# Unpacking 4-bit weights from 16-bit halves, with x rounded on ScalarE, in an attention and FFN kernel

## The chip, the cores and the metric

One NeuronCore of a Trainium2 chip runs the whole program. The metric is the device time of one execution in microseconds (us). Engines: PE is TensorE, DVE is VectorE, ACT is ScalarE, POOL is GpSimd, SP is SyncE, which here only issues DMAs.

## What is computed

`x` is 16 batches of 128x1024. First comes cross attention with a residual, on layer-normalised x, then an FFN on layer-normalised x whose three weight matrices are packed 4-bit values with a scale for each group of 64:

```
x = x + xattn(layernorm(x), ctx, ctx)            # 8 heads of 128, D = 128
msb = w >> 4 ; lsb = (w & 15 ^ 8) - 8            # one int32 holds one byte, so two signed nibbles
W1, W3, W2 = concat([msb, lsb], axis=1).reshape(-1, 64) * s[:, None]
a = y W1^T ; b = y W3^T ; out = x + (silu(a) * b) W2^T     # y = layernorm(x), hidden 2752
```

## The kernel before

**Stages.** The attention goes batch by batch (16 of them). In the same loop x is normalised for the FFN, two batches (a "pair") at a time. The FFN takes the batches in two halves of eight. For each half there is an *up* stage of 22 steps (NT; one step per 128 hidden columns, the last one half full) that makes a, b and h, and a *down* stage of 44 items (ITEMS), that multiplies h by W2. So the stages stand in this order: attention, up 0, down 0, up 1, down 1. The second half's x is loaded back, normalised and rounded during down 0 (pairs 4 to 7, `x_work`), and the first weights of up 1 are unpacked there too (`LATE`, `SCALE_AT`).

**Products.** Every fp32 operand is split into a high fp16 part and a low fp16 part, and each product takes three matmuls (high x high, high x low, low x high; L1033 to L1035 in up, L1152 to L1154 in down). In up, seven products stand for eight (a Strassen-like scheme): x and the two weight tiles are combined into seven blocks. A step has 7 x 4 x 3 = 84 matmuls with 512 columns, an item 24.

**The way of a weight tile.** SP loads a tile of packed words (`raw`). `unpack` on DVE (L1282 to L1322) clears the high bits, flips the nibbles' sign bits and packs two bytes' worth into one 32-bit word (L1292, L1295), then writes the upper nibbles (L1300, or L1309 and L1319 for the double tiles of W2, called duos) and the lower (L1302, or L1313) to `nat`, 16 bits each. SP has `nat` transposed by DMA into one of two `turned` buffers (L412). `scale` on DVE (L1342, in down L1373) makes (value - 8) x scale in `wf`. `nat` is one buffer: each unpack waits until the DMA transpose of the one before has landed (`w_turned`). For the seven blocks `wf` is then combined: DVE makes the sum and a difference (`combine_w`, L1357 and L1363), POOL two differences (`third_w` L612, `fourth_w` L616). `w_high` on ACT (L801) rounds each part to fp16, and `w_low` on POOL (L597) subtracts to get the low part. The parts are x (2 blocks), y0, y1 (1 each) and z (3 blocks). In down the same goes by L1373, L809 and L602.

**x.** `stats_2` on DVE (L1230), `rstd_2` on POOL, `norm_2` on ACT (L727) into `xc` (which is `wf`), `combine_x` on POOL (L571 to L576), `x_high` on DVE (L1280) and `x_low` on POOL (L581) in parts a, b, c, d, then `turn_x` on SP (L382), a DMA transpose. `load_pair` (L370) fetches a pair back in down 0. `load_acc` fetches the residual into which a down stage adds.

**Order.** Each engine runs a list written out by hand; the cross-engine order comes from semaphores alone. The DVE list of a step of up is: add_t3, add_c22 (L1394, L1399), scale of the next tile's second half (L1342), an unpack (call it unpack A), combine_w, add_c12 (L1403), make_h, add_c21, make_h (L1413, L1407), add_t2 (L1386), a second unpack (unpack B), h_low_0 (L1419), scale of the tile after (L1342). PE's first product of the next step (`p1`) waits for h_low_0.

## Time and profile before

| | us |
|---|---|
| median of 3 runs (lowest, highest) | 1662.34 (1659.55, 1666.85) |
| the profiled execution's own time | 1657.71 |
| its span | 1655.9 |
| PE busy | 1468.6 (89%) |
| DVE busy | 1194.3 (72%) |
| POOL busy | 768.7 (46%) |
| ACT busy | 466.1 (28%) |

The span is what the trace covers. PE's busy time counts overlapping matmuls of about 0.38 us that start 0.215 us apart, so it does not say how near PE is to its peak; starts and gaps do.

### The profile page before, as it was taken

Reading aid. Unit: us, or ns where it says so; the run is one execution under the profiler, and the core shown is the slowest. Engines: PE = TensorE matmul, PEld = TensorE weight load, DVE = VectorE, ACT = ScalarE, POOL = GpSimd, SP = SyncE. Lnnn points to the kernel's source line nnn. Section 1 sums busy time; section 2 is a strip of 40 time slices with the busy share of each in tenths; the row PEclk is TensorE's granted clock in tenths of the full one; section 3 lists DMA queues with packets and bytes.
Section 4 is the critical chain, followed back from the end, with each engine's and each line's share of the span. In section 5 each row is a group of like instructions: output and inputs, shape, how many; then the busy total and the mean of one; then the engine's idle time right before and its main releaser. Section 6 shows DMA issues by size and latency. Waiting matters only on the chain.

```text
span 1655.9 us, 19973 instructions
## 1 busy us (share of the span) xinstructions
PE 1468.6 (89%) x7105; PEld 728.2 (44%) x7105; DVE 1194.3 (72%) x1658; ACT 466.1 (28%) x842; POOL 768.7 (46%) x558
## 2 busy tenths in 40 slices
PE   8988877888998888998869698888899889999999
PEld 7877753333333333443324243333334334444443
DVE  5777768888888888577756558888888887544543
ACT  4655433333233333211101113333333332211110
POOL 2556545555555555265445335555555554222221
PEclk9998989999999999999989899999999999999999
DMA  4477834444444444276694854444444444365853
GB/s 138 160 193 174 191 103 109 103 103 102 98 99 102 103 102 106 63 185 142 141 232 102 163 140 102 102 103 102 103 100 102 102 102 97 103 120 106 200 104 93
DMA packets 361649, 202.74 MB, mean 122 GB/s; under 512 B 211826, under 2 KB 324174, under 8 KB 361550
## 3 DMA queue, kind: packets, MB, share of 16 engines
q1 hardware_dynamic: 257742, 133.02, 34.8%
q10 hardware_dynamic: 103808, 68.44, 16.7%
q8 instruction: 57, 0.93, 0.2%
q14 instruction: 42, 0.34, 0.1%
HBM read 135.34 MB, written 17.31 MB: 92 GB/s over the span
## 4 chain that ended last, share of the span: by engine, by line
PE 26%; DVE 25%; issue 21%; POOL 10%; DMA 7%; ACT 6%; SPq 5%; DVEq 0%; ACTq 0%; POOLq 0%
POOL w L597 7%; DVE raw L1292 5%; PE bank L1152 5%; PE bank L1153 5%; PE bank L1154 5%; DVE raw L1295 4%; DMA turned<-nat 4%; PE bank L1033 3%; PE bank L1034 3%; PE bank L1035 3%; ACT w L801 2%; SPq L382 2%; DVE tmp L1413 2%; DMA wf<-x_res 2%; ACT bank L825 2%
## 5 line engine op out<-in xcount | busy, mean ns | idle before, releaser
L1033 PE MATMUL bank<-xT,w 128*128 128x512 f16 x1208 | 465.8, 386 | 103.4 <-DVE hbuf L1419 84.5
L1034 PE MATMUL bank<-xT,w 128*128 128x512 f16 x1208 | 465.3, 385 | 0.0
L1035 PE MATMUL bank<-xT,w 128*128 128x512 f16 x1208 | 464.5, 384 | 0.0
L597 POOL TENSOR_TENSOR w<-wf,w 128x512 f16<-128x512 f32 (+2 forms) x174 | 334.2, 1922 | 250.5 <-ACT w L801 250.5
L801 ACT ACTIVATE w<-wf 128x512 f16<-128x512 f32 (+2 forms) x174 | 158.8, 936 | 575.6 <-PE bank L1035 332.6
L1152 PE MATMUL bank<-w,hbuf 128*128 128x512 f16 x672 | 259.4, 386 | 48.0 <-POOL w L602 47.8
L1153 PE MATMUL bank<-w,hbuf 128*128 128x512 f16 x672 | 259.2, 386 | 0.0
L1154 PE MATMUL bank<-w,hbuf 128*128 128x512 f16 x672 | 258.5, 385 | 0.0
L1033 PEld LDWEIGHTS bank<-xT,w 128*128 128x128 f16 x1208 | 119.2, 99 | 277.8 <-issue 120.4
L602 POOL TENSOR_TENSOR w<-w 128x512 f16<-128x512 f32 x88 | 105.9, 1203 | 239.3 <-ACT w L809 239.3
L1373 DVE SCALAR_TENSOR_TENSOR w<-turned,sc 128x512 f32<-128x512 int16 x88 | 106.6, 1211 | 141.3 <-POOL w L602 131.5
L1292 DVE SCALAR_TENSOR_TENSOR raw<-raw,consts 128x256 int32<-128x256 int32 (+1 forms) x130 | 178.7, 1375 | 34.3 <-DMA turned<-nat 34.2
L1035 PEld LDWEIGHTS bank<-xT,w 128*128 128x128 f16 x1208 | 119.8, 99 | 147.8 <-issue 9.1
L1034 PEld LDWEIGHTS bank<-xT,w 128*128 128x128 f16 x1208 | 119.5, 99 | 133.6 <-issue 7.1
L809 ACT ACTIVATE w<-w 128x512 f16<-128x512 f32 x88 | 55.4, 629 | 407.1 <-PE bank L1154 204.3
L1342 DVE SCALAR_TENSOR_TENSOR wf<-turned,sc 128x1024 f32<-128x1024 int16 x86 | 105.9, 1231 | 68.8 <-POOL w L597 44.7
L1152 PEld LDWEIGHTS bank<-w,hbuf 128*128 128x128 f16 x672 | 66.6, 99 | 134.9 <-POOL w L602 54.1
L1300 DVE SCALAR_TENSOR_TENSOR nat<-raw,consts 128x256 int32<-128x256 int32 x86 | 116.3, 1352 | 3.0
L1295 DVE SCALAR_TENSOR_TENSOR raw<-raw 128x256 int32<-128x256 int32 (+1 forms) x130 | 102.8, 791 | 4.5
L1154 PEld LDWEIGHTS bank<-w,hbuf 128*128 128x128 f16 x672 | 66.7, 99 | 82.2 <-issue 5.1
L1153 PEld LDWEIGHTS bank<-w,hbuf 128*128 128x128 f16 x672 | 66.6, 99 | 80.0 <-issue 4.1
L612 POOL TENSOR_TENSOR wf<-wf 128x512 f32<-128x512 f32 x42 | 57.7, 1374 | 87.7 <-DVE wf L1342 87.7
(121 smaller groups left out, 1631.5 us busy)
## 6 DMA issues: line engine op xcount, KB each, us to landing
sc<-s2T ACTq DMA_DIRECT2D x88, 256.0 KB, 4.2
raw<-in_L_ffn_w_dram SPq DMA_DIRECT2D x84, 256.0 KB, 3.0
sc<-s1T ACTq DMA_DIRECT2D x84, 256.0 KB, 4.5
sc<-s3T ACTq DMA_DIRECT2D x84, 256.0 KB, 3.9
hbuf<-in_x_dram SPq DMA_DIRECT2D x16, 512.0 KB, 4.7
hbuf<-in_ctx_dram SPq DMA_DIRECT2D x16, 512.0 KB, 5.6
x_res<-hbuf SPq DMA_DIRECT2D x16, 512.0 KB, 6.2
raw<-in_L_ffn_w_dram SPq DMA_DIRECT2D x40, 192.0 KB, 4.4
```

Of the source, the lines that this page charges most:

```text
L597: nc.gpsimd.tensor_tensor(w[:, :, 1, :], wf_part(part), w[:, :, 0, :], ALU.subtract).then_inc(s_lo[part], 1)
L801: nc.scalar.activation(w_part(n, part)[:, :, 0, :], wf_part(part), ACT.Copy).then_inc(s_hi[part], 1)
L1033: nc.tensor.matmul(dst, w_hi, x_hi, start=start, stop=False, skip_group_check=more)
L1034: nc.tensor.matmul(dst, w_hi, x_lo, start=False, stop=False, skip_group_check=more)
L1035: return nc.tensor.matmul(dst, w_lo, x_hi, start=False, stop=stop, skip_group_check=more)
L1152: nc.tensor.matmul(dst, h[:, 0, tok], w[:, 0, :], start=i == 0, stop=False)
L1153: nc.tensor.matmul(dst, h[:, 0, tok], w[:, 1, :], start=False, stop=False)
L1154: mm = nc.tensor.matmul(dst, h[:, 1, tok], w[:, 0, :], start=False, stop=False)
L1292: nc.vector.scalar_tensor_tensor(out=even, in0=even, scalar=0xFFFF, in1=flip, op0=ALU.bitwise_and, op1=ALU.bitwise_xor).then_inc(s_pack, 1)
L1295: nc.vector.scalar_tensor_tensor(out=even, in0=odd, scalar=16, in1=even, op0=ALU.logical_shift_left, op1=ALU.bitwise_xor).then_inc(s_pack, 1)
L1300: nc.vector.scalar_tensor_tensor(out=dst[:, :, 0, :], in0=even, scalar=4, in1=mask, op0=ALU.logical_shift_right, op1=ALU.bitwise_and)
L1373: nc.vector.scalar_tensor_tensor(out=w2f.rearrange("p (c r) -> p r c", r=4), in0=turned[:, g % 2, cols].rearrange("p (r c) -> p r c", r=4) ...
```

## The change

It has five parts. (1) `unpack` takes the low 16-bit half of every 32-bit word as a strided 16-bit operand: one `tensor_tensor` XOR on 512 (a duo: 640) 16-bit elements writes the packed result into the `turned` buffer that the tile will later be transposed into, and two ANDs (a duo: four ANDs and one shift) write `nat`. The upper nibble stays 16 times too large in single tiles; the scales (`winv_part`) and the offset of `scale` (`offset`, now a 128x1 operand where -8.0 was an immediate) make up for it. Since `turned` is written, unpack now also waits until the tile two before has been scaled (`s_w`). (2) In a step of up, unpack A stands ahead of `scale` on DVE, and the x part's `w_low` ahead of `third_w` on POOL. (3) `x_high` is on ACT. (4) In the attention the pairs are normalised at batches 2, 5, 8, 11 (before: 2, 5, 7, 9); the last pair's DMA transposes stand behind the loop over batches; `p6(0)` stands behind the last batch's `attend`. (5) In down 0 `load_pair` is issued an item earlier and used an item later, the residual loads are spread over more items, and the late weight tiles have other items.

```diff
-    FLIP = 0x00880088
-    MASK = 0x000F000F
+    FLIP, UPPER, LOWER, SHIFT = 0x00880088, 0x00F000F0, 0x000F000F, 4
...
-        NORM_AT = {2: 0, 5: 1, 7: 2, 9: 3}
-        LATE = {31: (NT, 0), 32: 2 * DUOS - 4, 35: (NT, 1), 36: 2 * DUOS - 3, 37: (NT + 1, 0), 38: 2 * DUOS - 2,
-                39: 2 * DUOS - 1, 40: (NT + 1, 1)}
-        SCALE_AT = {34: (NT, 0), 36: (NT, 1), 38: (NT + 1, 0), 42: (NT + 1, 1)}
+        NORM_AT = {2: 0, 5: 1, 8: 2, 11: 3}
+        def x_parts(b):
+            found = []
+            for at, pair in NORM_AT.items():
+                if b == at + 2:
+                    found += [(pair, part) for part in ("abcd" if pair == NP - 1 else "ab")]
+                if b == at + 3 and pair < NP - 1:
+                    found += [(pair, part) for part in "cd"]
+            return found
+        LATE = {32: (NT, 0), 34: 2 * DUOS - 4, 35: (NT, 1), 36: 2 * DUOS - 3, 37: (NT + 1, 0), 38: 2 * DUOS - 2,
+                40: 2 * DUOS - 1, 41: (NT + 1, 1)}
+        SCALE_AT = {35: (NT, 0), 37: (NT, 1), 39: (NT + 1, 0), 43: (NT + 1, 1)}
...
+        ACC_AT = {4: (0, 1), 5: (2, 3), 12: (4, 5), 13: (6, 7)}
...
             keep_residual(12)
+            for part in "abcd":
+                turn_x(NP - 1, part)
             keep_residual(13)
...
                         for p, at in x_work(k):
-                            if at == 0:
+                            if at == -1:
                                 load_pair(p)
-                            if 6 <= at <= 9:
-                                turn_x(p, "abcd"[at - 6])
+                            if 7 <= at <= 10:
+                                turn_x(p, "abcd"[at - 7])
...
             def step(n):
                 if not first(n):
                     w_low(n, "y0")
+                w_low(n + 1, "x")
                 if not is_end(n + 1):
                     third_w(n + 1)
-                w_low(n + 1, "x")
-                if not is_end(n + 1):
                     fourth_w(n + 1)
...
+            def x_high(p, part):
...
+                nc.scalar.activation(x16[:, j:j + count, 0, :], xc[:, j:j + count, :], ACT.Copy).then_inc(s_xhi[part], 1)
...
-                nc.vector.scalar_tensor_tensor(out=even, in0=even, scalar=0xFFFF, in1=flip, op0=ALU.bitwise_and,
-                                               op1=ALU.bitwise_xor).then_inc(s_pack, 1)
-                dve.wait_ge(s_pack, 2 * g + 1)
-                nc.vector.scalar_tensor_tensor(out=even, in0=odd, scalar=16, in1=even, op0=ALU.logical_shift_left,
-                                               op1=ALU.bitwise_xor).then_inc(s_pack, 1)
+                if g >= 2:
+                    dve.wait_ge(s_w, scalings[g - 2])
+                count = 10 * G if duo else K * G
+                packed = turned[:, g % 2, 0:count]
+                nc.vector.tensor_tensor(packed, rows.bitcast(i16)[:, 0:2 * count:2],
+                                        flip.bitcast(i16)[:, 0:1].to_broadcast([P, count]), ALU.bitwise_xor).then_inc(s_pack, 1)
...
-                    nc.vector.scalar_tensor_tensor(out=dst[:, :, 0, :], in0=even, scalar=4, in1=mask, op0=ALU.logical_shift_right,
-                                                   op1=ALU.bitwise_and)
-                    nc.vector.tensor_tensor(dst[:, :, 1, :], even, mask, ALU.bitwise_and).then_inc(s_unp, 1)
+                    for e, mask in enumerate((upper, lower)):
+                        last = nc.vector.tensor_tensor(dst[:, :, e, :], src, mask.unsqueeze(2).to_broadcast([P, K, G // 2]),
+                                                       ALU.bitwise_and)
...
-                nc.vector.scalar_tensor_tensor(out=w, in0=turned[:, g % 2], scalar=-8.0, in1=sc[:, g % 2, :],
+                nc.vector.scalar_tensor_tensor(out=w, in0=turned[:, g % 2], scalar=offset[:, 0:1], in1=sc[:, g % 2, :],
...
                     add_c22(n - 1)
+                unpack(place_of[(n + 2, 0)] if more else place_of[duo + 1])
                 if full and n != NT:
                     scale(n + 1, 1)
                 if first(n) and n > 0:
                     add_t2(n)
-                unpack(place_of[(n + 2, 0)] if more else place_of[duo + 1])
                 combine_w(n + 1)
```

DVE in a step of up, before: from unpack B through unpack A. Each row is an instruction with the semaphores that it waits for.

```order
L1292 SCALAR_TENSOR_TENSOR raw<-raw,consts 128x256 [waits w_turned0,raw_in1]
L1295 SCALAR_TENSOR_TENSOR raw<-raw 128x256 [waits s_pack]
L1300 SCALAR_TENSOR_TENSOR nat<-raw,consts 128x8x32 [waits s_pack]
L1302 TENSOR_TENSOR nat<-raw,consts 128x8x32
L1419 TENSOR_TENSOR hbuf<-bank,hbuf 128x512 [waits s_hhi0]
L1342 SCALAR_TENSOR_TENSOR wf<-turned,sc 128x1024 [waits s_lo_x,s_wz,sc_in0,w_turned0]
L1394 TENSOR_TENSOR tmp<-bank,tmp 128x512 [waits s_hlo1,s_p5]
L1399 TENSOR_TENSOR tmp<-bank,tmp 128x512 [waits s_t3,s_p7]
L1342 SCALAR_TENSOR_TENSOR wf<-turned,sc 128x1024 [waits s_lo_y0,s_lo_y1,sc_in1,w_turned1]
```

The same place in the changed kernel, as far as combine_w (L1374):

```order
L1308 TENSOR_TENSOR turned<-raw,consts 128x512 [waits s_w,w_turned0,raw_in1]
L1316 TENSOR_TENSOR nat<-turned,consts 128x8x32 [waits s_pack]
L1316 TENSOR_TENSOR nat<-turned,consts 128x8x32
L1436 TENSOR_TENSOR hbuf<-bank,hbuf 128x512 [waits s_hhi0]
L1359 SCALAR_TENSOR_TENSOR wf<-turned,offset,sc 128x1024 [waits s_lo_x,s_wz,sc_in0,w_turned0]
L1411 TENSOR_TENSOR tmp<-bank,tmp 128x512 [waits s_hlo1,s_p5]
L1416 TENSOR_TENSOR tmp<-bank,tmp 128x512 [waits s_t3,s_p7]
L1308 TENSOR_TENSOR turned<-raw,consts 128x512 [waits s_w,w_turned1,raw_in0]
L1316 TENSOR_TENSOR nat<-turned,consts 128x8x32 [waits s_pack]
L1316 TENSOR_TENSOR nat<-turned,consts 128x8x32
L1359 SCALAR_TENSOR_TENSOR wf<-turned,offset,sc 128x1024 [waits s_lo_y0,s_lo_y1,sc_in1,w_turned1]
L1374 TENSOR_TENSOR wf<-wf 128x512 [waits s_s3,s_w]
```

Unpack is one instruction shorter, and the second one (L1308 with w_turned1) now stands between add_c22 (L1416) and the scale whose end third_w waits for.

POOL in a step of up, before, from y0's w_low on:

```order
L597 TENSOR_TENSOR w<-wf,w 128x512 [waits s_hi_y0]
L612 TENSOR_TENSOR wf<-wf 128x512 [waits s_lo_z,s_w]
L597 TENSOR_TENSOR w<-wf,w 128x2x512 [waits s_hi_x]
L616 TENSOR_TENSOR wf<-wf 128x512 [waits s_s2]
L597 TENSOR_TENSOR w<-wf,w 128x512 [waits s_hi_y1]
```

and in the changed kernel, where w_low is L612, third_w L627 and fourth_w L631:

```order
L612 TENSOR_TENSOR w<-wf,w 128x512 [waits s_hi_y0]
L612 TENSOR_TENSOR w<-wf,w 128x2x512 [waits s_hi_x]
L627 TENSOR_TENSOR wf<-wf 128x512 [waits s_lo_z,s_w]
L631 TENSOR_TENSOR wf<-wf 128x512 [waits s_s2]
L612 TENSOR_TENSOR w<-wf,w 128x512 [waits s_hi_y1]
```

The x part (2x512) changed places with third_w.

SP in down 0 at items 6 to 9, before (L382 turns x, L412 turns weights, L370 loads the next pair):

```order
L382 DMA_TRANSPOSE xT<-w 128x16x128 [waits s_end1,s_xlo_a]
L412 DMA_TRANSPOSE turned<-nat 128x8x128 [waits s_w,s_unp]
L394 DMA raw<-in_L_ffn_w_dram 128x2x128 [waits s_unp]
L395 DMA raw<-in_L_ffn_w_dram 128x2x192
L382 DMA_TRANSPOSE xT<-w 128x16x128 [waits s_end1,s_xlo_b]
L382 DMA_TRANSPOSE xT<-w 128x16x128 [waits s_end1,s_xlo_c]
L370 DMA wf<-x_res 128x1024 [waits s_xlo_a,s_xlo_b,res_out1,res_out0]
```

and in the changed kernel (L397 turns x, L427 weights, L385 loads the pair):

```order
L397 DMA_TRANSPOSE xT<-w 128x16x128 [waits s_end1,s_xlo_a]
L385 DMA wf<-x_res 128x1024 [waits s_xlo_a,s_xlo_b,res_out1,res_out0]
L385 DMA wf<-x_res 128x1024
L397 DMA_TRANSPOSE xT<-w 128x16x128 [waits s_end1,s_xlo_b]
L427 DMA_TRANSPOSE turned<-nat 128x8x128 [waits s_w,s_unp]
```

The pair's load now stands behind one transpose of x and ahead of the other three.

## Rows read from the trace of the kernel before

**Rows 1.** Up 0, down 0, down 1: length; busy of PE, PEld, DVE, ACT, POOL; clock; DMA.

```profile
219.00:684.00 465.00, 406.72 (x1827) 179.06 (x1826) 373.54 (x431) 142.66 (x209) 241.57 (x149) 0.97 0.42 100
684.00:977.00 293.00, 245.77 (x1066) 105.63 (x1065) 196.19 (x284) 43.64 (x62) 133.95 (x96) 0.92 0.67 155
...
1418.00:1656.00 238.00, 233.47 (x1066) 103.83 (x1064) 107.26 (x207) 31.45 (x50) 52.26 (x45) 1.00 0.56 126
```

**Rows 2.** Timeline of DVE, two steps of up 0: start, duration, line.

```profile
395.62 3.28 DVE L1292 SCALAR_TENSOR_TENSOR raw<-raw,consts 128x256 int32<-128x256 int32 x1
...
405.05 1.23 DVE L1342 SCALAR_TENSOR_TENSOR wf<-turned,sc 128x1024 f32<-128x1024 int16 x1 [1.76 <-DMA turned<-nat]
...
406.65 1.38 DVE L1295 SCALAR_TENSOR_TENSOR raw<-raw 128x256 int32<-128x256 int32 x1
...
410.55 0.68 DVE L1357 TENSOR_TENSOR wf<-wf 128x512 f32<-128x512 f32 x1
...
411.94 0.69 DVE L1403 TENSOR_TENSOR bank<-bank,tmp 128x512 f32<-128x512 f32 x1
...
416.32 3.28 DVE L1292 SCALAR_TENSOR_TENSOR raw<-raw,consts 128x256 int32<-128x256 int32 x1
...
438.08 3.28 DVE L1292 SCALAR_TENSOR_TENSOR raw<-raw,consts 128x256 int32<-128x256 int32 x1
```

**Rows 3.** Timeline of POOL, the same step.

```profile
395.52 3.10 POOL L597 TENSOR_TENSOR w<-wf,w 128x1536 f16<-128x1536 f32 x1 [0.21 <-ACT w L801]
403.58 1.16 POOL L597 TENSOR_TENSOR w<-wf,w 128x512 f16<-128x512 f32 x1 [4.96 <-ACT w L801]
406.36 1.39 POOL L612 TENSOR_TENSOR wf<-wf 128x512 f32<-128x512 f32 x1 [1.62 <-DVE wf L1342]
407.71 2.30 POOL L597 TENSOR_TENSOR w<-wf,w 128x1024 f16<-128x1024 f32 x1
```

**Rows 4.** The chain of waits, the same two steps: start, duration, what.

```profile
400.19 4.84 DMA turned<-nat
...
423.66 0.43 PE bank L1034
```

**Rows 5.** Timeline of PE, the same step: what ended its idle time.

```profile
400.91 0.38 PE L1033 MATMUL bank<-xT,w 128*128 128x512 f16 x1 [2.30 <-DVE hbuf L1419]
```

**Rows 6.** Groups of DVE instructions by line and form: count | busy, mean ns | idle before.

```profile
L1302 DVE TENSOR_TENSOR nat<-raw,consts 128x256 int32<-128x256 int32 x86 | 38.6, 448 | 0.0
L1357 DVE TENSOR_TENSOR wf<-wf 128x512 f32<-128x512 f32 x42 | 28.5, 679 | 0.0
L1373 DVE SCALAR_TENSOR_TENSOR w<-turned,sc 128x512 f32<-128x512 int16 x88 | 106.6, 1211 | 141.3 <-POOL w L602 131.5 <-DMA sc<-s2T 5.6 <-DMA turned<-nat 4.1
L1280 DVE CAST w<-wf 128x1024 f16<-128x1024 f32 x24 | 30.3, 1274 | 1.2 <-POOL wf L576 1.2
L1267 DVE SCALAR_TENSOR_TENSOR hbuf<-bank,bo_col,hbuf 128x512 f32<-128x512 f32 x32 | 22.7, 744 | 7.5 <-PE bank L1022 7.0 <-issue 0.3
L1240 DVE SCALAR_TENSOR_TENSOR hbuf<-bank,hbuf 128x512 f32<-128x512 f32 x32 | 20.6, 682 | 1.7 <-PE bank L976 1.7
```

**Rows 7.** Line L1302 by itself: duration in ns, least, median and greatest.

```profile
L1302 DVE TENSOR_TENSOR nat<-raw,consts x86: 410/416/2336, 148.4 to 1376.0; 128x256 int32<-128x256 int32 x86
```

**Rows 8.** Who waited for whom, whole span: total us, times, longest.

```profile
PE bank L1152 <- POOL w L602: 47.8, 10, 15.3
...
DVE stats L1230 <- DMA wf<-x_res: 28.5, 4, 13.4
...
PE bank L961 <- DVE hbuf L1267: 17.5, 7, 4.9
...
ACT wf L727 <- POOL w L581: 15.5, 2, 8.0
```

**Rows 9.** Timeline of SP's queue near the end of down 0: three transposes of x.

```profile
909.99 12.16 SPq L382 DMA_TRANSPOSE xT<-w  x3
```

**Rows 10.** Timeline of POOL in the attention: the first of combine_x's three operations.

```profile
166.13 2.35 POOL L571 TENSOR_TENSOR wf<-wf 128x1024 f32<-128x1024 f32 x1
```

171 lines of the change are left out of this document (88 added, 83 removed).

## The prediction

> **What bounds the kernel now.** I read the stages first. PE's clock is at 0.92 to 1.00 of full speed in them, so at the upper of its two levels (2.4 GHz) but for short spells [rows 1]. Down 1 takes 238 us, with PE busy for 233.5 of it: there PE is the bound and nothing on DVE can help. Down 0 does the same 44 items in 293 us: 55 us are lost there [rows 1]. Up 0 is 465 us; in it DVE is the fullest engine after PE.
>
> Next, one step of up, on DVE. Unpack B starts at 395.62 and again at 416.32: a step is 20.70. The first instruction of unpack B takes 3.28, one of unpack A 1.38 [rows 2], where the same kind of work on 256 elements takes 0.41 [rows 7]. POOL shows why: z's w_low runs from 395.52 to 398.62, and unpack B's first instruction ends 0.28 behind it; third_w and x's w_low do the same to unpack A [rows 3]. A DVE instruction with both inputs in SBUF that starts while POOL works is held until POOL's instruction ends. PE waits 2.30 for h_low_0 (L1419), which stands behind unpack B [rows 5]. So the loop that sets the step is DVE's own list plus one wait of 1.76 for the transpose of unpack B's result, 4.84 from issue to landing [rows 2, 4]. This makes up the 20.70: unpack B up to the transpose's issue 4.57, the transpose 4.86 (in it DVE does L1419 to L1399 and waits 1.76), scale and unpack A 5.50 (405.05 to 410.55), combine_w 1.39, L1403 to the next unpack B 4.38 [rows 2, 4]. PE alone would need 20.70 - 2.30 = 18.4.
>
> In the whole span's waits, PE waited 47.8 for the low part of W2, in 10 places, the longest 15.3, and DVE waited 28.5 for the pair loaded back (7.1 each), the longest 13.4 [rows 8]. In the attention PE waited 17.5 for DVE's residual and ACT twice, 15.5 in all, to normalise a pair into a buffer that POOL still read [rows 8].
>
> **The unpack itself.** Two `scalar_tensor_tensor` on 256 elements become one XOR on 512. Its price is not in the trace. The nearest row is L1357, a `tensor_tensor` with 512 elements and two SBUF inputs, 0.68. The lower bound is 0.41 (L1302, half the elements: two per cycle), the upper 1.08, the usual time of L1373, whose 512 elements are strided and whose mean with holds is 1.21 [rows 6, 7]. I take 0.68: L1302 already reads every other word and shows no charge for it. A free unpack is then 0.68 + 0.38 + 0.41, about 1.5, against 1.7. A duo has six instructions where it had seven, and an XOR of 640 elements; I cost it at nothing, since in down PE covers it (DVE is busy 107 of 238 in down 1 [rows 1]). Without that cover it is within 0.41 either way, the price of a narrow instruction, for each of 44.
>
> **Is it still held?** All the new instructions have two SBUF inputs. L1302 is already a plain `tensor_tensor`, 0.41 when free and 2.34 at most, when POOL was at work [rows 7]. So I charge the hold in full. The Trainium skill (SBUF — State Buffer, Who interferes with whom) says that a VectorE instruction with two SBUF inputs contends with a GpSimd instruction that reads SBUF; by that rule, and by the row, changing the opcode saves no hold. Without any hold the step would sink to PE's 18.4, rival 3 below.
>
> **The step of up, laid out anew**, unpack B's start = 0. POOL's z starts at -0.10 as now, since both hang on the same make_h; it ends at 3.0. The XOR, held, ends at 3.0 + 0.28 + 0.27 = 3.55; with two ANDs, which overlap a little, the transpose is issued at 4.39 (now 4.57), and what follows on DVE is 0.2 earlier too. It lands at 4.39 + 4.86 = 9.25. On POOL y0's w_low moves up by the same 0.2, from 7.96 (403.58) to 7.76 [rows 3], and x's, no longer behind third_w, starts at 8.9 and holds DVE's second operand to 11.2. Unpack A, now in front of scale, can start at 9.25 and is held to 11.2; XOR to 11.75, scale at 12.45, to 13.7. Only now can third_w run, 13.75 to 15.0, and combine_w waits for it: L1357 at 15.2, where it now starts at 410.55 - 395.62 = 14.93 [rows 2]. Before, third_w was hidden behind unpack A; now DVE stands idle for it. combine_w and the rest (5.77) end the step at 20.96: 0.26 longer. To this comes the offset, now an operand: L1267 with such an operand takes 0.744, L1240 without 0.682 [rows 6], so 0.06 twice a step (once through x's w_low, once directly). Together +0.38 a step; some 37 of the 42 steps run in this rhythm: **+14 us**.
>
> **x_high to ACT.** 24 wide and 8 narrow instructions leave DVE, the wide ones 1.27 each with their holds [rows 6], half of them in the attention. There they stand in the loop DVE, residual, PE, where PE waited 17.5 [rows 8]; without them, and with the scales of the first tile loaded a batch earlier, I count 11 of those gone. The pairs at 8 and 11 take away ACT's two waits of 15.5 together; PE felt some 10 of that, and 2 more as slower clock after them. Against it: on ACT x_high b stands before the next batch's exponentials and waits for combine_x, whose first operation takes 2.35 and the other two half the width each, about 4.9 [rows 10]. Between nothing and 5 a pair, I take 3, for four pairs 12; and the last pair's four transposes now come last, 2. Net 23 - 14 = **-9** (bounds -20 to +3). The hand-over to up 0, with p6 behind attend, lets the last residual through earlier: **-2**.
>
> **Down 0.** The pair load stands ahead of the next transpose and the use one item later: an item is 5.2 (238 / 44 is 5.4 with the ends [rows 1]), so each load has some 8 more, against waits of 7.1 in the mean [rows 8]. Of PE's 47.8 I put 29 down to it: the longest, 15.3, and two of about 7, the size of DVE's wait [rows 8]. I count 25 of these 29 gone. The moved order has its price on SP's queue: the transposes of x (three took 12.16 to issue [rows 9]) now fall between the late weight tiles, and unpack of a late duo stands one item before its use. Eight late unpacks wait in turn for `nat`, each a transpose (4.84) and its own 1.5 to 2.3; over ten items that is 55 against PE's 52, so of the 19 that are left of the 47.8 most stay lost, and I count 2 as saved: net **-27** (bounds -36 to -15). The residual loads move too, off the pairs' loads; counted in that.
>
> **Sum** against the profiled execution's own time: 1657.7 + 14 - 9 - 2 - 27 = 1633.7, so **1634 us**. The median of the runs shown is 1662.3, 4.6 above that execution; their spread covers it, and I do not add it. About 0.5%, 8 us, is what a measurement of this kernel can tell from no change.
>
> **Rivals.**
> 1. *The XOR runs at two elements per cycle* (0.41): both unpacks and what hangs on them 0.27 shorter, 0.54 a step, 20 in all: 1614. For it: 16-bit operands. Against: its input steps over every other halfword. The Trainium skill (VectorE: DVE Perf Modes, Mode 2×_1P) wants 16-bit tensors with step ±1 for that rate; by that rule the sum stays 1634. 12%.
> 2. *The strided XOR is slow*, 1.08 as L1373: 0.80 more a step, 30 in all: 1664, no change. Against it stands L1302's stride. 6%.
> 3. *The unpacks are not held*: up to 20.7 + 0.4 - 18.4 = 2.7 a step, 99 in all: 1535. Against it stands 2.34 in rows 7. 5%.
> 4. *The order in down 0 gives nothing back*, as SP's transposes are as late as before and the late tiles starve PE: -5 in place of -27: 1656, no change. For it: rows 9. 10%.
> 5. *Slower: PE's wait ahead of p1 and p2 grows until its clock falls in each step.* PE is idle 2.7 a step and would be idle for 3.1. The step that starts at 416.32 ran 21.77, not 20.70 [rows 2]: in it matmuls stand 0.43 apart [rows 4], twice the usual 0.215, the lower level (1.2 GHz), behind this wait of 2.30. Five steps of the 37 are like it. A step would have two such places, 2.1 ahead of p1 and 0.8 ahead of p2, 1.05 to pay at each fall. With one and a half falls in each of the 32 others that is +50: 1684. It decides from one fall in each of them (+34) on; fewer leave the time within 0.5%. Against it: the same wait mostly left the clock alone. 10%.
>
> **How the numbers follow.** Forecast 57%, rivals as given. Faster by over 0.5%: forecast, 1 and 3, 0.74; within: 2 and 4, 0.16; slower: 5, 0.10. The forecast's own bounds, attention -20 to +3 and down 0 -36 to -15, move it between about 1614 and 1658. The range that holds the time 8 times in 10 is 1600 to 1664: it takes in rivals 1, 2 and 4 and leaves 3 and 5 out.
>
> **What would show it.** Steps of up at 21.1, with DVE idle for third_w ahead of combine_w, and both XORs at up to 3.6 while POOL works, 0.68 when free. ACT's waits for POOL L581 gone, a new one for combine_x. DVE's wait for the pair under 8 in all, PE's waits for the low part of W2 some 20. Wrong if up steps are shorter than now, if the XOR's free time is not near 0.68, or if down 0 is still over 280.

## The result, and the profile after

The changed kernel takes **1591.6 us** (median of 4 runs, 1590.4 to 1592.8) against 1660.9 for the kernel before on the same chip (4 runs, 1655.4 to 1666.9): a ratio of 0.958, 95% interval 0.955 to 0.962. The forecast was 1634, the range 1600 to 1664. The direction was right and the size was not: the time fell by 69 us by the medians, and by 65 in the profiled executions, where 24 were forecast. The result lies below the range.

Where it went is read off one instruction that runs once per step of up, 21 times in each half: `add_t2` on DVE (L1386 before, L1403 after). The times between its starts in the timeline of DVE cut both executions at the same places:

| us | to the first add_t2 | first step | 18 steps of up 0 | last step | down 0 | up 1 | span |
|---|---|---|---|---|---|---|---|
| before | 234.5 | 36.7 | 374.6 | 23.6 | 312.6 | 421.9 | 1655.9 |
| after | 221.5 | 30.3 | 369.4 | 20.8 | 281.6 | 415.3 | 1591.0 |
| difference | -13.0 | -6.4 | -5.2 | -2.8 | -31.0 | -6.6 | -64.9 |

"Down 0" here reaches from the last add_t2 of the first half to the first of the second, so it is a little more than the stage. Down 1 is unchanged (238 in both). Of up 1's 6.6, its 18 middle steps have 2.8 (373.4 to 370.6), its first step 2.2 and its last 1.6. The stages in the changed kernel, with the columns of [rows 1] (up 0, down 0, down 1):

```profile
206.00:666.00 460.00, 411.15 (x1865) 182.64 (x1864) 368.17 (x398) 147.20 (x216) 245.41 (x151) 0.98 0.43 101
666.00:935.00 269.00, 250.44 (x1092) 106.86 (x1090) 198.54 (x248) 59.93 (x78) 133.38 (x98) 0.96 0.78 180
1353.00:1591.00 238.00, 233.47 (x1066) 103.83 (x1064) 111.28 (x187) 31.45 (x50) 52.20 (x45) 1.00 0.60 126
```

Down 0 is 269 for 293, its clock 0.96 for 0.92. Who waited for whom in the whole span of the changed kernel (total us, times, longest), for [rows 8]:

```profile
DVE wf L1374 <- POOL wf L627: 59.7, 40, 1.8
DVE turned L1308 <- DMA turned<-nat: 31.3, 21, 3.5
PE bank L1177 <- POOL w L617: 16.3, 11, 3.8
PE bank L1058 <- DVE hbuf L1436: 75.9, 38, 2.9
DVE stats L1255 <- DMA wf<-x_res: 8.8, 4, 2.8
```

The wait of combine_w for third_w is there, 1.5 in each step, as forecast. PE's wait for W2's low part is 16.3 where some 20 were forecast, the pair's 8.8 where under 8 was. The groups of DVE (count | busy, mean ns | idle before), for [rows 6, 7]:

```profile
L1308 DVE TENSOR_TENSOR turned<-raw,consts 128x512 int16<-128x512 int16 x86 | 184.3, 2143 | 22.7 <-DMA turned<-nat 22.0 <-DVE w L1390 0.5
L1316 DVE TENSOR_TENSOR nat<-turned,consts 128x256 int32<-128x256 int32 x172 | 156.0, 947 | 3.0
L1359 DVE SCALAR_TENSOR_TENSOR wf<-turned,offset,sc 128x1024 f32<-128x1024 int16 x86 | 110.4, 1285 | 3.7 <-DMA turned<-nat 2.2 <-POOL wf L631 1.5
```

The XOR's mean of 2.14 is mostly hold; its least is 0.67, so the price taken, 0.68, was right. Now two steps of up 0, timeline of DVE (start, duration, line; in brackets the idle time before and what ended it):

```profile
375.77 3.56 DVE L1308 TENSOR_TENSOR turned<-raw,consts 128x512 int16<-128x512 int16 x1
385.04 2.35 DVE L1308 TENSOR_TENSOR turned<-raw,consts 128x512 int16<-128x512 int16 x1 [1.73 <-DMA turned<-nat]
387.42 0.76 DVE L1316 TENSOR_TENSOR nat<-turned,consts 128x256 int32<-128x256 int32 x2
388.10 1.28 DVE L1359 SCALAR_TENSOR_TENSOR wf<-turned,offset,sc 128x1024 f32<-128x1024 int16 x1
390.86 0.69 DVE L1374 TENSOR_TENSOR wf<-wf 128x512 f32<-128x512 f32 x1 [1.48 <-POOL wf L627]
...
396.63 3.55 DVE L1308 TENSOR_TENSOR turned<-raw,consts 128x512 int16<-128x512 int16 x1
404.16 0.69 DVE L1308 TENSOR_TENSOR turned<-raw,consts 128x512 int16<-128x512 int16 x1
404.89 3.53 DVE L1316 TENSOR_TENSOR nat<-turned,consts 128x256 int32<-128x256 int32 x2
408.34 1.27 DVE L1359 SCALAR_TENSOR_TENSOR wf<-turned,offset,sc 128x1024 f32<-128x1024 int16 x1
411.09 0.69 DVE L1374 TENSOR_TENSOR wf<-wf 128x512 f32<-128x512 f32 x1 [1.48 <-POOL wf L627]
...
416.86 3.56 DVE L1308 TENSOR_TENSOR turned<-raw,consts 128x512 int16<-128x512 int16 x1
```

There are **two kinds of step**. The first is 20.86 long (375.77 to 396.63) and is the one that the prediction laid out: unpack A's XOR starts 9.27 into it (forecast 9.25), waits for the transpose, is held by POOL, and combine_w starts at 15.09 (forecast 15.2). The second is 20.23 long (396.63 to 416.86). In it DVE never waits for the transpose: unpack A's XOR starts at 7.53, runs free in 0.69, and its ANDs are held instead. Of the 18 middle steps 12 are of the second kind; every third is of the first, two of these 21.6 long, with a spell of lower clock (the granted clock is 0.92 from 252.0 to 273.6 us, one of the two, and 1.00 in the step behind it).

The kernel before had the second kind too, next to the step that the prediction read. DVE (first three rows), then POOL:

```profile
416.32 3.28 DVE L1292 SCALAR_TENSOR_TENSOR raw<-raw,consts 128x256 int32<-128x256 int32 x1
425.64 1.23 DVE L1342 SCALAR_TENSOR_TENSOR wf<-turned,sc 128x1024 f32<-128x1024 int16 x1 [1.65 <-POOL w L597]
431.13 0.68 DVE L1357 TENSOR_TENSOR wf<-wf 128x512 f32<-128x512 f32 x1
...
424.28 1.15 POOL L597 TENSOR_TENSOR w<-wf,w 128x512 f16<-128x512 f32 x1 [4.96 <-ACT w L801]
```

Here scale waits for POOL's w_low of y0 (424.28 to 425.43), not for a transfer. (That this step is 21.77 long comes later in it, from a spell of lower clock: 0.92 granted from 416.3 to 438.1 us.) The waits of DVE in the kernel before, between 250 and 650 us (total, times, longest), say how often each:

```profile
DVE wf L1342 <- POOL w L597: 21.5, 13, 1.7
DVE wf L1342 <- DMA turned<-nat: 11.0, 6, 2.0
```

and the transposes of weights, L412, between 250 and 660 us (duration of the issue in ns, least, median, greatest):

```profile
L412 SPq DMA_TRANSPOSE turned<-nat x39: 1232/1232/1339, 256.4 to 651.7; - x39
...
DMA to landing us min/median/max: 3.0/3.1/5.0
```

The transpose lands after **3.1** us in the median; 4.84 was one of the late ones.

### The profile page after: what moved, and what is told of

It reads as the page before. It is cut to its first block, busy times and chain, and to the rows that moved or that the text cites. A ratio compares the mean times of both kernels' runs of the same rounds, so it can differ in the third digit from the quotient of the medians.

```text
span 1591.0 us, 19851 instructions
## 1 busy us (share of the span) xinstructions
PE 1454.4 (91%) x7105; PEld 721.6 (45%) x7105; DVE 1163.5 (73%) x1501; ACT 494.9 (31%) x874; POOL 763.6 (48%) x560
## 4 chain that ended last, share of the span: by engine, by line
DVE 44%; PE 27%; issue 9%; DMA 7%; POOL 5%; SPq 4%; ACT 4%; DVEq 1%; ACTq 0%; POOLq 0%
DVE turned L1308 12%; DVE nat L1316 7%; PE bank L1177 5%; DMA turned<-nat 5%; PE bank L1179 5%; PE bank L1178 5%; DVE wf L1359 4%; PE bank L1058 3%; PE bank L1059 3%; POOL wf L627 3%; PE bank L1060 3%; DVE w L1390 2%; DVE bank L1430 2%; DVE tmp L1430 2%; ACT hbuf L714 2%
## 5 line engine op out<-in xcount | busy, mean ns | idle before, releaser
L612 POOL TENSOR_TENSOR w<-wf,w 128x512 f16<-128x512 f32 (+2 forms) x174 | 340.0, 1963 | 237.3 <-ACT w L823 237.3
L1177 PE MATMUL bank<-w,hbuf 128*128 128x512 f16 x672 | 257.7, 383 | 16.4 <-POOL w L617 16.3
L1308 DVE TENSOR_TENSOR turned<-raw,consts 128x512 int16<-128x512 int16 (+1 forms) x130 | 229.5, 1766 | 37.0 <-DMA turned<-nat 31.3
L1390 DVE SCALAR_TENSOR_TENSOR w<-turned,sc 128x512 f32<-128x512 int16 x88 | 118.6, 1348 | 139.9 <-POOL w L617 132.6
L1316 DVE TENSOR_TENSOR nat<-turned,consts 128x256 int32<-128x256 int32 x172 | 156.0, 947 | 3.0
L1359 DVE SCALAR_TENSOR_TENSOR wf<-turned,offset,sc 128x1024 f32<-128x1024 int16 x86 | 110.4, 1285 | 3.7 <-DMA turned<-nat 2.2
L627 POOL TENSOR_TENSOR wf<-wf 128x512 f32<-128x512 f32 x42 | 53.7, 1278 | 80.4 <-DVE wf L1359 80.4
L631 POOL TENSOR_TENSOR wf<-wf 128x512 f32<-128x512 f32 x42 | 53.6, 1276 | 72.7 <-DVE wf L1380 72.7
```

The lines of the kernel that those rows point to most:

```text
L612: nc.gpsimd.tensor_tensor(w[:, :, 1, :], wf_part(part), w[:, :, 0, :], ALU.subtract).then_inc(s_lo[part], 1)
L1177: nc.tensor.matmul(dst, h[:, 0, tok], w[:, 0, :], start=i == 0, stop=False)
L1308: nc.vector.tensor_tensor(packed, rows.bitcast(i16)[:, 0:2 * count:2], flip.bitcast(i16)[:, 0:1].to_broadcast([P, count]), ALU.bitwise_xor ...
L1316: last = nc.vector.tensor_tensor(dst[:, :, e, :], src, mask.unsqueeze(2).to_broadcast([P, K, G // 2]), ALU.bitwise_and)
L1359: nc.vector.scalar_tensor_tensor(out=w, in0=turned[:, g % 2], scalar=offset[:, 0:1], in1=sc[:, g % 2, :], op0=ALU.add, op1=ALU.mult).then_ ...
L1390: nc.vector.scalar_tensor_tensor(out=w2f.rearrange("p (c r) -> p r c", r=4), in0=turned[:, g % 2, cols].rearrange("p (r c) -> p r c", r=4) ...
```

## The experiments

All are ratios to the kernel before, run beside it. The cuts of the table above, for each kernel's profiled execution:

| kernel | median | ratio (95%) | to add_t2 | first | 18 steps | last | down 0 | up 1 |
|---|---|---|---|---|---|---|---|---|
| e1 order only | 1656.1 | 0.997 (0.996-0.999) | 235.3 | 33.8 | 375.0 | 20.7 | 314.9 | 422.0 |
| e2 all but order | 1595.3 | 0.962 (0.959-0.964) | 222.5 | 30.5 | 369.5 | 20.8 | 280.6 | 416.4 |
| e6 pairs only | 1635.7 | 0.986 (0.984-0.988) | 237.3 | 36.5 | 373.8 | 20.7 | 290.8 | 421.3 |
| e16 all but pairs | 1620.1 | 0.975 (0.972-0.977) | 222.8 | 30.3 | 369.6 | 20.8 | 308.9 | 417.4 |
| e3 x_high on DVE | 1598.3 | 0.963 (0.960-0.966) | 227.7 | 30.3 | 368.8 | 20.8 | 282.6 | 414.2 |
| e5 old pair table | 1610.7 | 0.971 (0.969-0.973) | 240.3 | 30.3 | 369.5 | 20.8 | 281.5 | 415.3 |
| e4 h_low_0 first | 1565.8 | 0.944 (0.941-0.946) | 221.8 | 30.3 | 359.8 | 18.6 | 282.7 | 402.3 |
| e7 short z | 1524.1 | 0.918 (0.916-0.920) | 222.5 | 30.8 | 337.2 | 18.9 | 280.8 | 379.9 |
| e9 e4, old order | 1564.0 | 0.943 (0.940-0.945) | 223.2 | 30.5 | 357.0 | 18.6 | 282.7 | 401.0 |
| e8 e4, third_w on DVE | 1541.7 | 0.930 (0.928-0.932) | 220.4 | 29.0 | 348.0 | 18.6 | 283.5 | 388.9 |
| e12 e8, fourth_w too | 1585.8 | 0.955 (0.953-0.958) | 217.6 | 29.2 | 370.5 | 18.9 | 280.4 | 412.1 |
| e14 e8, z split | 1534.9 | 0.925 (0.923-0.927) | 220.9 | 29.5 | 345.7 | 18.5 | 282.4 | 386.8 |
| e17 e14, c12 first | 1533.8 | 0.924 (0.922-0.927) | 217.8 | 29.1 | 344.2 | 19.7 | 279.9 | 386.8 |
| e18 e14, c12 mid | 1526.8 | 0.920 (0.918-0.923) | 221.4 | 29.4 | 340.7 | 19.7 | 278.4 | 382.6 |
| e20 e17, early scales | 1538.8 | 0.927 (0.924-0.929) | 224.6 | 30.3 | 343.7 | 19.7 | 282.0 | 387.4 |
| e19 early scales | 1614.2 | 0.973 (0.970-0.975) | 220.3 | 30.3 | 380.1 | 20.8 | 280.2 | 422.9 |

Two executions of the same code differ too: up to the first add_t2 it is 220.3 to 223.2 in the seven kernels that don't edit the changed kernel there, and 234.5 to 237.3 in the three that don't edit the kernel before; down 0 is 280.2 to 282.7 in the first seven but e16. Differences of 3 in these columns say nothing. In the column up to the first add_t2 it can be more: e17 and e20, the same there, have 217.8 and 224.6, and are 6.7 apart already at their first load of scales (171.75 and 178.46).

The last step of up 0 is 20.7 in e1 and in e6, which have no edit in common; before, it was 23.6 in the one execution profiled. So its 2.8 is not put down to the change. The same goes for the 1.6 of up 1's last step, which is 22.4 before and in e1, but 20.7 in e6.

### Order or unpack: e1 and e2

e1 is the kernel before with this (and, on POOL, `w_low(n + 1, "x")` ahead of `third_w`); e2 is the changed kernel with both undone.

```diff
+                unpack(place_of[(n + 2, 0)] if more else place_of[duo + 1])
                 if full and n != NT:
                     scale(n + 1, 1)
                 if first(n) and n > 0:
                     add_t2(n)
-                unpack(place_of[(n + 2, 0)] if more else place_of[duo + 1])
                 combine_w(n + 1)
```

> The kernel before with one part of the change: in a step of up, unpack A stands ahead of scale on DVE, and x's w_low ahead of third_w on POOL. Unpack code, attention and down 0 are as before. Theory 1 (the steps in which the transpose lands after 3.1 us wait for POOL's w_low of y0 ahead of scale, 1.65, and unpack A now fills that wait): up's steps fall by 0.2 to 0.5 in the mean, 8 to 16 us in all, about 1650. Theory 2 (the order costs 0.26 a step, as predicted, and it is the new unpack that made up's steps shorter): 8 to 12 us slower, about 1672.

> The changed kernel with the order in a step of up put back: scale ahead of unpack A on DVE, third_w ahead of x's w_low on POOL. Theory 1 (the order fills a wait): 8 to 16 us slower than the changed kernel, about 1603, with DVE waiting for w_low of y0 ahead of scale again. Theory 2 (the new unpack shortened the steps, the order costs): up to 10 us faster than the changed kernel, about 1581.

With the kernel before and the changed one this makes two parts by two. The 18 steps take 374.6 before, 375.0 with the order alone, 369.5 with the unpack alone and 369.4 with both; in up 1 it is 373.4, 374.3, 370.2 and 370.6. **The new unpack gives 5.1 or 5.6 in up 0 and 3.2 or 3.7 in up 1; the order gives nothing in the mean**. A part of this is the number of steps with a spell of lower clock, about 1 longer each (3, 2, 1 and 2 in up 0). By kind of step: an undisturbed step with the early landing is 20.6 before, 20.45 with the order, 20.4 with the unpack, 20.2 with both; one with the late landing 20.7, 21.1, 20.5, 20.9. So on undisturbed steps, two early to one late, the unpack is worth about 0.2 a step. The order gains 0.15 to 0.2 where y0's w_low was waited for, and loses 0.3 to 0.4 where the transfer is late. At two to one that is about even.

Neither theory holds for e1: it is 4.6 us faster by the medians, not 8 to 16, and not slower. In its profiled execution the first step is 2.9 shorter (36.7 to 33.8); e2, though, has the first step of the changed kernel but for 0.2 (30.5, 30.3), so the order gives that only while the rest is old. Neither holds for e2 either: it is 3.7 us above the changed kernel, in another comparison with the intervals touching, and as good as equal in all cuts but up 1 (416.4, 415.3).

### Down 0: e6 and e16

e6 is the kernel before with the pairs of down 0 loaded one item earlier and used one item later; e16 the changed kernel with just that undone. The edit, shown for SP:

```diff
-            return [(NP + r, k - 1 - 8 * r) for r in range(NP) if 0 <= k - 1 - 8 * r <= 9]
+            return [(NP + r, k - 1 - 8 * r) for r in range(NP) if -1 <= k - 1 - 8 * r <= 10]
...
-                            if at == 0:
+                            if at == -1:
                                 load_pair(p)
-                            if 6 <= at <= 9:
-                                turn_x(p, "abcd"[at - 6])
+                            if 7 <= at <= 10:
+                                turn_x(p, "abcd"[at - 7])
```

> The kernel before with one part of the change: in down 0 each pair is loaded one item earlier and used one item later than before, while the late weight tiles stay where they were. Theory 1 (of down 0's 31 us most are the wait for the pair loaded back): down 0 falls by 20 to 28 us, about 1637. Rival (the late weight tiles' new places, with the earlier residual loads, bring half or more): 5 to 15 us, about 1650.

> The changed kernel with the pairs of down 0 loaded and used at their old items; the late weight tiles and residual loads stay as changed. Theory 1 (the pair's earlier load gives 22 of down 0's 31, as it did alone): 18 to 26 us slower than the changed kernel, about 1613. Rival (the two parts overlap, each would have given most of it alone): 5 to 12 us slower, about 1600.

The pair's part takes 21.8 off down 0 when it comes first (312.6 to 290.8), 27.3 when it comes last (308.9 to 281.6). All else together takes 3.7 when it comes first and 9.2 when it comes last; both are to be seen beside the 3 by which the same code varies. Theory 1 of both stands, e16 with 28.5 us by the medians a little beyond its 18 to 26. The waits in e6 from 640 to 990 us suggest why the rest then counts for more: the pair's is 5.4 where it was 28.5, and DVE waits for transposes instead, 41.7 in 13 places (24.8 in 8 before). With the late tiles' new places this is 8.7 in 5 in the changed kernel, and 6.9 in 4 in e16, where the pairs are at their old items; the new unpack and the moved residual loads are in both as well. In e6:

```profile
DVE stats L1230 <- DMA wf<-x_res: 5.4, 2, 3.8
DVE raw L1292 <- DMA turned<-nat: 41.7, 13, 9.4
PE bank L1152 <- POOL w L602: 29.4, 13, 10.3
```

and in e16:

```profile
PE bank L1177 <- POOL w L617: 43.6, 9, 13.2
```

That last wait, PE's for the low part of W2 between 680 and 990 us, is 47.1 before, 29.4 with the pair's part, 43.6 with all else and 14.7 with both.

### The attention: e3 and e5

e3 moves `x_high` back to DVE, e5 undoes the table of pairs; each leaves the rest as changed.

```diff
-        NORM_AT = {2: 0, 5: 1, 8: 2, 11: 3}
+        NORM_AT = {2: 0, 5: 1, 7: 2, 9: 3}
...
-            for part in "abcd":
-                turn_x(NP - 1, part)
```

> The changed kernel with x_high back on DVE, in the attention and in down 0; the table of pairs, the hand-over and all else as changed. Theory 1 (x_high on DVE stands in the attention's loop DVE, residual, PE, and its move gives most of what the attention gained): the first step of up starts 8 to 15 us later, about 1602 in all; down 0 the same within 3 us, as PE covers it. Rival (the other table of pairs, with the last pair's turns behind the loop, or the hand-over gave it): within 3 us of the changed kernel.

> The changed kernel with the pairs normalised at batches 2, 5, 7 and 9 again and the last pair's transposes inside the loop; x_high stays on ACT. Theory 1 (the late pairs take away ACT's two waits for POOL, 15.5 together, of which PE felt some 10): 7 to 12 us slower than the changed kernel, about 1600. Rival (x_high's move alone did it): within 3 us.

To the first add_t2 it is 221.5 with both, 227.7 without x_high's move, 240.3 without the table, 234.5 without either; this last is the kernel before, which lacks the other edits of the hand-over as well. The table, with those edits, is worth 6.8 on top of the old x_high (234.5 to 227.7), but 18.8 once x_high is on ACT. The difference of 12 is clear of the spread of 7; the single values of x_high's move are not: on the old table it costs 5.8, on the new one it gains 6.2. e3 is 6.8 us above the changed kernel by the medians, with the intervals touching, under the 8 to 15 of its theory 1 and over the 3 of the rival. e5 is 19 us above, where 7 to 12 were expected. Its waits from 60 to 236 us fit this (PE, then ACT): ACT's two waits for POOL are back, and now x_high stands behind them in ACT's list; PE waits for ACT, 16.5, where it waited 4.7 before.

```profile
PE bank L1034 <- ACT hbuf L702: 16.5, 5, 6.2
...
ACT wf L735 <- POOL w L593: 15.6, 2, 8.1
```

### What holds up: e4, e7, e9

e4 puts an instruction with a PSUM operand into the time in which unpack B is held:

```diff
+                if not first(n):
+                    h_low_0(n - 1)
                 if more:
                     unpack(place_of[duo if is_end(n + 2) else (n + 2, 1)])
-                if not first(n):
-                    h_low_0(n - 1)
```

> The changed kernel with h_low_0 ahead of unpack B on DVE. h_low_0 has an operand in PSUM and isn't held by POOL; unpack B would start about 0.7 later, but its first instruction is held by POOL's z to the same end. Theory 1 (DVE's own list, hold included, sets the step): the 0.7 disappear in the hold, 0.5 to 0.7 a step less, 20 to 26 us faster than the changed kernel, about 1568. Rival (what sets the step is the chain from hbuf to p1 on PE, or z's w_low itself waits for what h_low_0 makes): no change within 5 us, or slower.

e7 covers one block of three with z's w_low, from the third tile of each half on. It leaves out the low parts of the other two blocks, so its products lack them:

```diff
+                if part == "z" and 2 <= n % NT:
+                    w, f = w[:, 0:1], f[:, 0:1]
```

> The changed kernel with POOL's w_low of z over one block of three from the third tile of each half on (the low parts of the other two are left out, the product leaves that out of its values). POOL's instruction is then 1.1 long in place of 3.1. Theory 1 (POOL's hold on unpack B is part of what sets the step): the XOR of unpack B takes 0.7 to 1.6 in place of 3.56 and the step falls by 1.9 at most, until PE's own 18.4 bounds it: 1.5 to 1.9 a step, 50 to 65 us, about 1530. Rival (the transpose's landing or POOL's later list takes the hold's place): under 0.7 a step, 1565 or more.

Both theories 1 stand: 26 us faster and 67 us faster than the changed kernel by the medians (forecast 20 to 26 and 50 to 65, so e7 is 2 beyond). In e4 the steps are 20.0, all alike, as every transpose in up 0 now lands within 3.3. So the 26 have two sources: a step with the early landing is only 0.24 shorter (20.24 to 20.0), because DVE now waits 0.6 for the transpose in each step, and every third step is 0.87 shorter (20.86), as its late landing is gone. DVE and, in the last row, POOL in e4:

```profile
413.02 0.69 DVE L1436 TENSOR_TENSOR hbuf<-bank,hbuf 128x512 f16<-128x512 f32 x1 [0.27 <-ACT hbuf L872]
413.63 2.60 DVE L1308 TENSOR_TENSOR turned<-raw,consts 128x512 int16<-128x512 int16 x1
...
412.58 3.10 POOL L612 TENSOR_TENSOR w<-wf,w 128x1536 f16<-128x1536 f32 x1 [0.21 <-ACT w L823]
```

L1436 starts while POOL works and takes 0.69, as ever: it isn't held. The XOR behind it ends at 416.23, 0.55 behind POOL, as it did when it started 0.6 earlier. The Trainium skill (SBUF — State Buffer, Who interferes with whom) says that a VectorE instruction with at most one SBUF input, outside the modes that use both port pairs, does not contend with GpSimd; this trace agrees, 0.69 beside POOL's 3.10. In e7 the XOR takes 1.61 and again ends 0.55 behind POOL, and the step is 18.6 (every third 18.9), near PE's own as the prediction had it (18.4). DVE and POOL in e7:

```profile
403.84 1.61 DVE L1310 TENSOR_TENSOR turned<-raw,consts 128x512 int16<-128x512 int16 x1
...
403.75 1.15 POOL L614 TENSOR_TENSOR w<-wf,w 128x512 f16<-128x512 f32 x1 [0.21 <-ACT w L825]
```

> The changed kernel with h_low_0 ahead of unpack B, and with the order in up put back (scale ahead of unpack A, third_w ahead of x's w_low). Theory (with 0.7 more slack at the transpose's landing the new order's idle time for third_w, 1.47 a step, is what costs; the old order waits for w_low of y0 instead, 1.65 less the 0.7): within 0.3 a step of the same kernel with the new order (1566), so 1560 to 1578. Rival (third_w is hidden behind unpack A and nothing takes its place): 1 a step less, 1530.

e9 (e4 with both lists back in the old order) took 1564.0, e4 1565.8, with steps of 19.8 and 20.0. The theory stands: the order makes next to no difference here either.

### Toward a better kernel: e8, e12, e14, e17, e18

e8 builds on e4; POOL's third_w goes, and combine_w begins with

```diff
                     dve.wait_ge(s_w, scaled((n, 1)))
+                    after(dve, s_lo["z"], k - 1)
+                    nc.vector.tensor_tensor(wf[:, 4, :], wf[:, 0, :], wf[:, 2, :], ALU.subtract).then_inc(s_s3, 1)
                     dve.wait_ge(s_s3, k)
```

> The changed kernel with h_low_0 ahead of unpack B (as in the run that took 1566) and third_w computed by DVE, in front of the first operation of combine_w, so that DVE no longer waits 1.47 for POOL there. It costs DVE 0.68 to 0.75. Theory (DVE's list with its waits sets the step of 20.0): 0.7 to 0.8 a step less, 19.2 to 19.3, about 1536. Rival (DVE then waits for another: the scales, ACT or PE): under 0.3 a step, 1555 or more.

24 us faster than e4, steps of 19.3: the theory's number. The instruction costs 0.69 on DVE and takes a wait of 1.47 away.

e12 does the same with fourth_w (`wf[:, 6, :]`, behind combine_w's last operation).

> The kernel that took 1542 (h_low_0 ahead of unpack B, third_w on DVE), with fourth_w on DVE too, behind combine_w. It adds 0.7 to DVE's list and ends what z's w_low waits for earlier. Theory (z's w_low starts by ACT's cast of z, which stands behind h's cast, so an earlier fourth_w buys nothing): 0.7 a step slower, about 1569. Rival (the cast of z goes first and z's hold ends earlier): 1542 or less.

It is slower by 44, more than either expected. In e12 (timeline; first two rows DVE, then POOL and PE):

```profile
406.41 1.50 DVE L1365 TENSOR_TENSOR wf<-wf 128x512 f32<-128x512 f32 x1
407.95 0.69 DVE L1367 TENSOR_TENSOR wf<-wf 128x512 f32<-128x512 f32 x1
...
406.21 1.16 POOL L612 TENSOR_TENSOR w<-wf,w 128x512 f16<-128x512 f32 x1 [3.23 <-ACT w L806]
...
410.51 0.39 PE L1041 MATMUL bank<-xT,w 128*128 128x512 f16 x1 [2.52 <-ACT tmp L822]
```

With fourth_w gone from POOL, w_low of y1 starts earlier, in time to hold combine_w's second operation (1.50 for 0.69). The added instruction and the new hold make 1.5, all ahead of the silu, and PE waits 2.52 where it waited 0.99 in e8. The steps alternate between 20.0 or 20.1 and 20.9; why is open.

e14 splits z's w_low on POOL (three instructions of 512 in place of one of 1536) on top of e8:

```diff
+                if part == "z":
+                    for j in range(2):
+                        nc.gpsimd.tensor_tensor(w[:, j:j + 1, 1, :], f[:, j:j + 1], w[:, j:j + 1, 0, :], ALU.subtract)
+                    w, f = w[:, 2:3], f[:, 2:3]
```

> The kernel that took 1542, with POOL's w_low of z in three instructions of 512 in place of one of 1536. Theory 1 (a DVE instruction with both inputs in SBUF is held until the POOL instruction that runs ends, not until the queue is empty): unpack B's XOR takes under 1.6 in place of 2.60, and z's low part ends about 0.9 later; up to 0.7 a step less, until PE's 18.6 bounds it, about 1520 to 1530. Rival (the hold goes on through all three, or the later end of z or of what follows makes up for it): within 0.2 a step, 1535 or more.

```profile
405.60 0.68 DVE L1303 TENSOR_TENSOR turned<-raw,consts 128x512 int16<-128x512 int16 x1
406.31 2.55 DVE L1311 TENSOR_TENSOR nat<-turned,consts 128x256 int32<-128x256 int32 x2
...
404.55 2.74 POOL L614 TENSOR_TENSOR w<-wf,w 128x512 f16<-128x512 f32 x2 [0.22 <-ACT w L818]
407.25 1.33 POOL L616 TENSOR_TENSOR w<-wf,w 128x512 f16<-128x512 f32 x1
```

Theory 1 is right on the mechanism: the XOR is not held through POOL's list, it got in between. But the ANDs behind it then took the hold (2.55 for 0.76), so a step lost only 0.1, and the time is what the rival said, 1535.

e17 and e18 move `add_c12(n - 1)`, which has a PSUM operand and which ACT's silu waits for, from behind combine_w to between unpack A and scale (e17), or to between scale and combine_w (e18):

```diff
                 if full and n != NT:
                     scale(n + 1, 1)
+                if not first(n):
+                    add_c12(n - 1)
...
                 combine_w(n + 1)
                 if not first(n):
-                    add_c12(n - 1)
                     make_h(n - 1, 1)
```

> The kernel that took 1535 (h_low_0 first, third_w on DVE, z's low part split), with add_c12 between unpack A and scale on DVE. PE has ended p3 by then; silu and the copy of p1 on ACT can start earlier, so DVE's wait of 0.73 for ACT and PE's of 0.85 for ACT go. Theory (both waits set the step, with DVE's list): 19.2 falls to PE's own 18.5 or 18.6, 22 to 28 us less, about 1510. Rival (ACT's casts behind scale, w's z or y1, then end later by what add_c12 and the longer list take): under 0.2 a step, 1527 or more.

> The same with add_c12 between scale and combine_w. Theory: the same end, 18.5 to 18.7, about 1510 to 1515, since scale isn't delayed and ACT still has its input 2 us earlier. Rival: as in the kernel before it.

e18's diff is the one shown. e17 came to 19.1 a step and 1533.8, e18 to 18.9 and 1526.8. ACT's wait and PE's for ACT are gone in both, but PE now waits 0.8 (e17) and 0.7 (e18) for add_t2. DVE's own list is nearly full: in a step of e18 it idles only for the transpose (0.59) and for ACT (0.44). So the rival holds for e17, and e18 lies between its theory and the rival. **e18 is the fastest kernel that computes the whole reference**: 0.920 of the kernel before, 65 us below the changed one.

### Why every third transpose is late: e19 and e20

One of ACT's two loads of scales per step is issued some 4.5 us earlier, behind w_high of y1:

```diff
                 w_high(n + 1, "y1")
+                if n % NT + 2 <= END:
+                    load_sc(n // NT * 2 * DUOS if is_end(n + 2) else (n + 2, 1))
...
                 if n % NT + 2 <= END:
-                    load_sc(n // NT * 2 * DUOS if is_end(n + 2) else (n + 2, 1))
                     w_high(n + 2, "x")
```

> The changed kernel with one of the two loads of scales per step issued some 4.5 us earlier on ACT's queue, behind w_high of y1, so that it has landed when the transpose of unpack B's result is issued (now it is issued 3.8 before the transpose and lands after 3.9 in the median). Theory 1 (a load of scales in flight makes the transpose late in every third step): all transposes land after 3.0 to 3.3, steps of 20.9 become 20.2, about 8 us faster, 1584. Rival (something else makes it, which comes back every third step): steps of 20.9 stay, within 3 us.

> The kernel with add_c12 between unpack A and scale, with that load of scales issued earlier as well. Theory 1: where the transpose still landed late in some steps this takes it away, 0 to 5 us faster than without it. Rival: the load's issue, 1.27 on ACT in front of silu, delays ACT: 0.3 a step or more, 10 us slower.

e19's rival holds on the landings, but it is 23 us slower where "within 3 us" was expected. The late landings stay (up to 4.9; steps of 20.9 among those of 20.7, about every third), so this load of scales in flight is not their cause. Nor is the other one alone: in the changed kernel it is issued 1.9 behind the transpose in late steps (382.04 behind 380.15) and on-time ones (402.90 behind 401.01) alike. The moved issue stands in front of ACT's silu (L847):

```profile
394.74 1.27 ACTq L782 DMA_DIRECT2D sc<-s3T  x2
396.21 0.66 ACT L847 ACTIVATE bank<-bank,a_scale 128x512 f32<-128x512 f32 x1 [0.87 <-DVE bank L1421]
...
415.60 1.27 ACTq L782 DMA_DIRECT2D sc<-s3T  x2
416.91 0.66 ACT L847 ACTIVATE bank<-bank,a_scale 128x512 f32<-128x512 f32 x1 [0.71 <-DVE bank L1421]
```

The first pair is a step with a late landing: add_c12 (L1421) ends at 396.18, and the silu would not have started earlier. In the second add_c12 ends at 416.42 and the issue at 416.87, so the silu comes 0.5 later. That is the 20.7 for 20.2 of two steps in three; the third stays 20.9; and 4 steps of the 18 are 22.4 long, where two are 21.6 in the changed kernel. In e20 and e17 every landing is within 3.3 anyway. e20 is slower than e17 by 5 in the medians, between its theory and its rival, but its steps are the same, 19.1: most of what differs lies ahead of the first add_t2 (224.6 for 217.8), and arises where the two kernels have the same code.

The traces show something else that comes with the late landings. The DMA view lists a queue q8, of the kind "instruction", with one packet of 0.02 MB now and then. Between 300 and 560 us (255 to 500 in the changed kernel), in the kernel before, the changed one, e1, e2, e7, e12 and e19, 28 transposes of weights take 4.3 us or more, and each has such a packet 0.9 to 3.0 us after its issue, most at 2.6 to 2.9 (in the kernel before, one at 403.0 for the transpose issued at 400.19). Of all others only two have one there, both in e1: they land after 3.1 and 3.9. In e4, e17 and e18, where none lands late, no packet falls in that stretch of a transpose. This would also explain the rhythm, since in the changed kernel a packet comes at 382.8 and the next that hits a transpose at 444.4, three steps later. It is a coincidence in time, with one exception, and no run moved the packet by itself, so the cause is not shown.

## Why the prediction missed

**The unpack's price and hold: right.** XOR 0.67 free, held to 3.56 (forecast 3.55); the scalar operand makes scale 1.28 for 1.22. Rivals 1 and 3 fall by these rows, rival 2 as well.

**The step laid out anew: right in its places for the step it was read from, too long in its sum.** combine_w starts at 15.09 where 15.2 was worked out, and the wait for third_w came as forecast (1.48). With the operand's 0.12 the forecast for this step was 21.08, 0.38 longer than 20.70; that kind of step takes 20.86, 0.16 longer.

**The step that failed: "the loop that sets the step is DVE's own list plus one wait ... for the transpose of unpack B's result, 4.84 from issue to landing"**, carried over to all 37 steps. That landing is the late one of three. In the other two thirds it takes 3.1, and scale waited for POOL's w_low of y0; there unpack A in front of scale fills the wait and its first instruction runs before POOL can hold it. The forecast was +0.38 a step; by e1 and e2 the order is worth about nothing in the mean (-0.15 to -0.2 twice, +0.3 to +0.4 once), and what remains is the shorter unpack, about 0.2 a step. Measured: -0.29 in the mean of up 0's 18 steps and -0.16 in up 1's, -8 in all where +14 was forecast. That is 22 of the 41 us that separate forecast (-24) and trace (-65). The other 6.6 by which up is shorter are the first step of up 1 (2.2) and the two last steps (2.8 and 1.6), the latter of which vary by as much between executions without an edit. The profile had it: "DVE wf L1342 <- POOL w L597" stood above the transfer's wait in the waits of this stage, 13 times to 6. A row that occurs is not the row that is typical.

**Attention and hand-over: right in sign, too small.** -11 forecast, -13.0 and -6.4 in the trace, 8 of the 41. ACT's waits for POOL L581 are gone and x_high's for combine_x came as forecast, 10.7 in 4 places. x_high's move and the later pairs were priced one by one and added; e3 and e5 show that they don't add, and x_high's own share is not clear of the spread. Of the first step's 6.4, the order gives 2.9 when alone (e1) but 0.2 on top of the rest (e2); the rest lies in the unpack or the hand-over and was not taken apart.

**Down 0: the term was right**, -27 forecast, -31.0 measured, inside its bounds (-36 to -15). The pair's part was put at 25 and is 22 to 27. The late tiles were put at 2; they, the residual loads, x_high's move and the new unpack together are 4 to 9, and how much of that is the late tiles' was not separated. Rival 4 falls.

**Rival 5, the clock.** PE's wait ahead of p1 for h_low_0, 2.30 before, was 1.95 and 2.11 in the two steps shown and did not grow; five steps are 21.6 long after, five were 21.6 to 21.8 before. It falls too.

## What to carry to other kernels

Before a periodic loop is laid out from one period, list its length over all periods, and for each wait in it ask how many periods have it: two kinds of step that differ by 0.1 in length can be bound by different things, and an edit then helps one and hurts the other. An edit's value also depends on what goes with it: price two edits on the same queue together. And where an engine is held by another, put instructions that can't be held into that time: moving one such line (e4) was worth 26 us, though a part of that came from late landings that it happened to remove. The change's whole rewrite of the unpack gave about 9 in the steps of up.
